# The first experts' tokens in one chunk and three, and a new order of the work, in a five-layer block kernel

### What is the reference?

```python
x = x + 0.5 * L0_ffn(layernorm(x))     # "F1": 8 experts, top 2, width 512, silu(x Wg) * (x Wu) @ Wd
x = x + L0_attn(layernorm(x))          # "A": gated recurrence over each sequence, 192 channels
x = x + 0.5 * L0_ffn(layernorm(x))     # "F2": the same weights as F1
x = x + 0.5 * L1_ffn(layernorm(x))     # "G1": 16 experts, top 4 within 2 of 4 groups, width 128
x = x + L1_attn(layernorm(x))          # "B": causal attention, 16 heads of 8, with a bias by distance
x = x + 0.5 * L1_ffn(layernorm(x))     # "G2": the same weights as G1
```

### What does the change do?

F1 and F2 are each done in a part of chunk 0 alone (15 blocks) and a part of chunks 1 to 3 (31 blocks), in place of two parts of 23. Each part has a `sorted_y` of its own; the parts of F1 and F2 with the same tokens share a `sorted_x`. The planner takes, of the pieces that could begin soonest on an engine, the one with the longest chain of work behind it, and `g_gate`, `g_up` and `g_down` stand 40 us back in this. Before, the pieces went by a fixed list, with the F blocks' pieces on ACT and DVE first.

The weights of G are loaded to a place of their own and no longer wait for the last block of F2, nor do the splitting of these weights, `g_wbc` and G1's products. F has tiles of its own for its hidden values (`f_gt`, `f_hid`), F's logits and the recurrence's projections are single f32 products where there were three f32r ones each, the recurrence's 2 x 64 last channels are packed into one product, and its gates and inputs are shorter pieces. The second set of PSUM banks for G's gate and up is used only in the last two chunks of G2; chunk 0 of G1 sums its experts in another bank. n_hi and n_lo hold two chunks instead of four. All of x is loaded ahead of the weights.

```diff
...
-PARTS = [(0, 1), (2, 3)]
-PART_OF = {c: h for h, cs in enumerate(PARTS) for c in cs}
-TILES = [list(range(TI * cs[0], TI * cs[-1] + TI)) for cs in PARTS]
+FLAG = 1
+XN = 2
+
+
+
+PARTS = dict(F1=[(0,), (1, 2, 3)], F2=[(0,), (1, 2, 3)])
+JF = [(s, h) for s in ("F1", "F2") for h in range(len(PARTS[s]))]
+CHUNKS = [PARTS[s][h] for s, h in JF]
+JOB_OF = {(s, c): j for j, (s, h) in enumerate(JF) for c in PARTS[s][h]}
+TILES = [list(range(TI * cs[0], TI * cs[-1] + TI)) for cs in CHUNKS]
 MOST = max(len(tiles) for tiles in TILES)
 BK = [(2 * len(tiles) * P + E0 * (P - 1)) // P for tiles in TILES]
 GK = [-(-n // 4) for n in BK]
 FPAD = 4 * max(GK)
-JF = [(s, h) for s in ("F1", "F2") for h in range(len(PARTS))]
-Q0, N0, M0 = ([sum(size[h] for _, h in JF[:j]) for j in range(len(JF) + 1)] for size in ([len(t) for t in TILES], BK, GK))
+Q0, N0, M0 = ([sum(size[:j]) for j in range(len(JF) + 1)] for size in ([len(t) for t in TILES], BK, GK))
+
+SORTS = len(PARTS["F1"])
+ROOM = [max(n for n, (s, h) in zip(BK, JF) if h == b) for b in range(SORTS)]
+ARRIVED = [sum(32 * len(TILES[i]) for i in range(j + 1) if JF[i][1] == JF[j][1]) for j in range(len(JF))]
 JG = [(s, c) for s in ("G1", "G2") for c in range(CH)]
 ATTENDS = range(2, 6)
+EARLY = (0,)
+DOUBLED = range(6, 8)
 DRAINS = (3, 7)
...
-BEGINS = dict(x0=6.5, x1=10., x2=32., x3=33., consts=4., smalls=16., wf=45., wg=60., zeros=25.)
+BEGINS = dict(x0=6.5, x1=7.5, x2=9., x3=10., consts=4., smalls=16., wf=32., wg=50., zeros0=10., zeros1=36.)
...
+    if stage in ("G1", "G2"):
+        j = JG.index((stage, c))
+        if j >= XN:
+            out[3][1].append(("g_up", E1 * (j - XN) + E1 - 1))
+    if stage == "B":
+        out[3][1].append(("f_down", N0[-1] - 1))
...
+        for i in range(3):
+            lane += [(("rec_project", c, i), [("ln_copy", "A", c), ("setup",)]),
+                     (("rec_gates", c, i), [("rec_project", c, i)] + [("rec_down", c - 1)] * (c > 0))]
+            if i:
+                k = i - 1
+                lane += [(("rec_keep", c, k), [("rec_gates", c, i)]), (("rec_half", c, k), [("rec_gates", c, i)]),
+                         (("rec_value", c, k), [("rec_half", c, k)]), (("rec_input", c, k), [("rec_value", c, k), ("rec_keep", c, k)]),
+                         (("rec_scan", c, k), [("rec_input", c, k)])]
+        lane += [(("rec_down", c), [("rec_scan", c, 0), ("rec_scan", c, 1)]), (("rec_add", c), [("rec_down", c)])]
...
-            [(("w_split", q), [("f_down", N0[-1] - 1), ("wg",)]) for q in range(4)]]
+            [(("w_split", q), [("wg",)]) for q in range(4)]]
...
-                     + ([("g_down", n - 4)] if n >= 4 else [last_f])))
+                     + ring("g_down", n, 4)))
     out.append(muls)
-    out.append([(("g_wbc", n), [("route_out", n // E1), last_f] + ring("g_weigh", n, 4)) for n in range(total)])
+    out.append([(("g_wbc", n), [("route_out", n // E1)] + ring("g_weigh", n, 4)) for n in range(total)])
...
+BONUS = dict(g_gate=-40., g_up=-40., g_down=-40.)
...
-                first = e in ("ACT", "DVE") and queue[0][0][0] in ("f_silu", "f_mul", "f_xcopy", "f_yout")
-                queues.append([(0 if first else 1, i), e, queue, 0])
-    queues.sort(key=lambda q: q[0])
...
-            pick.append(next(h for h in heads if h[0] <= soon))
+            pick.append(max((h for h in heads if h[0] <= soon), key=lambda h: (urgent[h[1][1][h[1][2]][0]] + BONUS.get(h[1][1][h[1][2]][0][0], 0.))))
...
-        n_hi = sb("n_hi", [P, TOK], f32r)
-        n_lo = sb("n_lo", [P, TOK], f32r)
-        a_hi = sb("a_hi", [P, CT], f32r)
-        a_lo = sb("a_lo", [P, CT], f32r)
+        aT = sb("aT", [P, 2, CT])
+        n_hi = sb("n_hi", [P, XN, CT], f32r)
+        n_lo = sb("n_lo", [P, XN, CT], f32r)
...
+        w_in, = early(("w_in", [P, E1, 2 * P], f32))
+        w_lo = sb("w_lo", [P, E1, 2 * P], f32r)
+        w_hi = sb("w_hi", [P, E1, 2 * P], f32r)
+        w_dn = sb("w_dn", [P, E1, P])
+        wbc = sb("wbc", [P, 4, CT])
...
+        def sum_of(j):
+            return pg[1][:, :] if j in EARLY else py[:, :]
...
-            def logits(stage, c, e, off):
-                pe.wait_ge(ln_hi, nth("ln_hi", stage, c))
-                pe.wait_ge(ln_lo, nth("ln_lo", stage, c))
+            def f_logits(stage, c):
+                pe.wait_ge(ws_in, 16)
+                pe.wait_ge(ln_copied, nth("ln_copy", stage, c))
+                take("pb", (f_lg, nth("f_lg", stage, c)))
                 for t in range(TI):
-                    s = slice(c * CT + t * P, c * CT + (t + 1) * P)
-                    last = mm3(pb[:, t * e:(t + 1) * e], n_hi[:, s], n_lo[:, s], ws_hi[:, off:off + e], ws_lo[:, off:off + e])
-                return last
-
-            def f_logits(stage, c):
...
+            def rec_project(c, i):
+
+                pe.wait_ge(ln_copied, nth("ln_copy", "A", c))
+                until = (rec_got, nth("rec_value", c, i - 1)) if i else (rec_sig, nth("rec_gates", c, 0))
+                take(("pa", "pb", "pg1")[i], until)
                 pe.wait_ge(setup_dve, 1)
-                pe.wait_ge(ln_hi, nth("ln_hi", "A", c))
-                pe.wait_ge(ln_lo, nth("ln_lo", "A", c))
-                m = 2 * c + k
-                take("pa", (rec_sig, 3 * m + 1))
-                take("pb", (rec_in, m + 1))
-                for i, bank in enumerate((pa, pb)):
-                    o = (2 * k + i) * P
-                    last = mm3(bank[:, :], ws_hi[:, o:o + P], ws_lo[:, o:o + P], a_hi[:, :], a_lo[:, :])
...
+            def vpad_clear():
+                pool.wait_ge(f_dmm, last_f)
                 link(nc.gpsimd.memset(vpad[:, :, :, :], 0.0))
-                nc.gpsimd.memset(vpad[:, :, :, HD:HD + 1], 1.0).then_inc(setup_pool, 1)
...
-                    dve.wait_ge(wg_in, 16 * 4)
-                    dve.wait_ge(f_dmm, last_f)
+                    dve.wait_ge(wg_in, 32 * 4)
                 s = slice(4 * q, 4 * q + 4)
-                src = wg[:, s, 0:2 * P]
-                link(nc.vector.tensor_copy(w_hi[:, s, :], src))
-                nc.vector.tensor_copy(w_dn[:, s, :], wg[:, s, 2 * P:3 * P])
-                tt(w_lo[:, s, :], src, w_hi[:, s, :].bitcast(f32), ALU.subtract).then_inc(w_split, 1)
+                link(nc.vector.tensor_copy(w_hi[:, s, :], w_in[:, s, :]))
+                tt(w_lo[:, s, :], w_in[:, s, :], w_hi[:, s, :].bitcast(f32), ALU.subtract).then_inc(w_split, 1)
...
+            def rec_half(c, k):
+                dve.wait_ge(rec_sig, nth("rec_gates", c, k + 1))
+                ts(value[k], value[k], 0.5, 0.5, ALU.mult, ALU.add).then_inc(rec_half_done, 1)
+
+            def rec_value(c, k):
+                dve.wait_ge(rec_half_done, nth("rec_half", c, k))
+                bank, bias = ((pb[:, :], bf_up[:, 0:1]), (pg[1][EH - P:P, :], bf_up[EH - P:P, 1:2]))[k]
+                stt(value[k], bank, bias, value[k], ALU.add, ALU.max).then_inc(rec_got, 1)
...
-            load_x(1)
+            sp.dma_start(ws[:, :], ws_d).then_inc(ws_in, 16)
+            for c in range(1, CH):
+                load_x(c)
             for dst, src in smalls:
                 sp.dma_start(dst, src).then_inc(smalls_in, 16)
             for e in range(E0):
                 sp.dma_start(wf[:, e, :], wf_d[e]).then_inc(wf_in, 16)
-            for c in range(2, CH):
-                load_x(c)
             for q in range(4):
-                sp.dma_start(wg[:, 4 * q:4 * q + 4, :].rearrange("p e n -> p (e n)"), wg_d[q]).then_inc(wg_in, 16)
+                s = slice(4 * q, 4 * q + 4)
+                src = wg_d[q].rearrange("p (e n) -> p e n", e=4)
+                sp.dma_start(w_in[:, s, :], src[:, :, 0:2 * P]).then_inc(wg_in, 16)
+                sp.dma_start(w_dn[:, s, :], src[:, :, 2 * P:3 * P]).then_inc(wg_in, 16)
             for name, *at in ORDER["SP"]:
                 mine[name](*at)
             sp.wait_ge(stored, 16 * CH)

...
```

More of the change, by code:

```diff
@@ L114, in banks @@
         taking, n = table is TAKES, piece[1]
-        second = n // E1 not in ATTENDS and n % 2
+        second = n // E1 in DOUBLED and n % 2
         if taking == (name in ("g_gate", "g_up")):
@@ L118, in banks @@
     if table is TAKES:
-        if name == "ln_turn" and piece[1] in ("A", "B"):
-            out += "H"
-        if name == "f_logits" and piece[2] == PARTS[PART_OF[piece[2]]][0]:
+        if name == "ln_turn":
+            out += "XY"[turned(*piece[1:])] if piece[1] in TURNS else "H" * (piece[1] == "B")
+        if name == "rec_project":
+            out += "abh"[piece[2]]
+        if name == "f_logits" and piece[2] == CHUNKS[JOB_OF[piece[1:]]][0]:
             out += "R"
-        if name == "f_down" and piece[1] == f_blocks_of(f_group_of(piece[1]))[0] or name == "g_down" and piece[1] % E1 == 0:
+        if name == "f_down" and piece[1] == f_blocks_of(f_group_of(piece[1]))[0]:
             out += "y"
-    elif name == "rec_project" and piece[2] == 1 or name == "att_v" and piece[2] == NB - 1:
+        if name == "g_down" and piece[1] % E1 == 0:
+            out += "yh"[piece[1] // E1 in EARLY]
```

(109 more changed lines are left out.)

248 lines of the change are left out of this document (123 added, 125 removed).

### Where does the old version spend its time?

How to read it: one execution, slowest core, us unless ns; L and a number is a source line. 1 busy time by engine, 2 the same in 40 slices (tenths; PEclk the granted TensorE clock), 3 DMA queues, 4 the chain that set the end, 5 groups by cost and what they waited for, 6 DMA issues and landing times.

```text
span 983.8 us, 16032 instructions
## 1 busy us (share of the span) xinstructions
PE 851.8 (87%) x5472; PEld 645.3 (66%) x5472; DVE 582.8 (59%) x1552; ACT 392.8 (40%) x642; POOL 326.0 (33%) x318
## 2 busy tenths in 40 slices
PE   3379999955999489837999899899989998999998
PEld 2279988855899489824665466566655665655665
DVE  4444457743777286568564377666786576747432
ACT  1034445422444145312434555345535544455332
POOL 1660061047103720074451232123323222233554
PEclk9999999986999699967998999899999999999999
DMA  9732120013111310212321111111111111222332
GB/s 338 283 97 66 36 84 20 22 49 100 40 36 41 110 38 27 67 46 75 102 91 33 43 56 44 45 54 56 44 56 47 52 55 41 58 66 76 121 122 71
DMA packets 60791, 71.59 MB, mean 73 GB/s; under 512 B 5908, under 2 KB 40228, under 8 KB 60712
## 3 DMA queue, kind: packets, MB, share of 16 engines
q1 hardware_dynamic: 50296, 58.73, 18.6%
q0 software_dynamic: 4096, 8.40, 2.8%
q10 hardware_dynamic: 6320, 3.43, 1.2%
HBM read 55.99 MB, written 14.55 MB: 72 GB/s over the span
## 4 chain that ended last, share of the span: by engine, by line
PE 41%; DVE 7%; ACT 2%; issue 2%; DVEq 0%
PE py L737 10%; PE pexp L808 2%; PE pmax L783 2%; PE pg L588 2%; PE pu L588 2%; PE pg L589 2%; PE pg L590 2%; PE pmax L785 2%; PE pc L823 2%; PE pu L590 2%; PE pu L589 2%; PE pexp L810 2%; PE pexp L588 1%; DVE mpad L1355 1%; PE pexp L590 1%
## 5 line engine op out<-in xcount | busy, mean ns | idle before, releaser
L1035 POOL TENSOR_TENSOR hid<-hid,wbc 128x512 f32<-128x512 f32 x128 | 164.8, 1289 | 326.0 <-DVE hid L1313 325.7
L737 PE MATMUL py<-hid,w_dn 128*128 128x512 f32 x256 | 134.6, 610 | 0.0
L884 ACT ACTIVATE gate<-pg 128x512 f32<-128x512 f32 x92 | 54.8, 596 | 141.9 <-PE pg L650 141.9
L1210 DVE TENSOR_TENSOR hid<-pu,gate 128x512 f32<-128x512 f32 x92 | 63.3, 688 | 81.3 <-ACT gate L884 52.6
L650 PE MATMUL pu<-xT,wcur 128*128 128x128 f32 x736 | 102.5, 284 | 5.0 <-DVE hid L1210 2.5
L650 PE MATMUL pg<-xT,wcur 128*128 128x128 f32 x736 | 104.0, 287 | 2.8 <-ACT xT L867 2.7
L1022 POOL DMA_INDIRECT yk<-sorted_y,slots x64 | 62.2, 971 | 131.3 <-DMA sorted_y<-yb 112.2
L678 PE MATMUL py<-wf,hid 128*128 x736 | 99.1, 278 | 0.9 <-DVE yb L1217 0.6
L650 PEld LDWEIGHTS pu<-xT,wcur 128*128 128x128 f32 x736 | 93.7, 199 | 7.8 <-issue 4.1
L650 PEld LDWEIGHTS pg<-xT,wcur 128*128 128x128 f32 x736 | 95.3, 202 | 5.0 <-ACT xT L867 4.2
L1313 DVE SCALAR_TENSOR_TENSOR hid<-pu,b,gate 128x512 f32<-128x512 f32 x96 | 71.8, 747 | 38.0 <-ACT gate L916 33.1
(11 more groups left out here) (229 smaller groups left out, 1638.1 us busy)
## 6 DMA issues: line engine op xcount, KB each, us to landing
wbc<-w_scr SPq DMA_DIRECT2D x128, 256.0 KB, 3.2
wf<-in_wf SPq DMA_DIRECT2D x8, 768.0 KB, 12.2
xb<-sorted_x SPq DMA_DIRECT2D x20, 256.0 KB, 3.0
sorted_y<-yb SPq DMA_DIRECT2D x20, 256.0 KB, 2.3
wg<-in_wg SPq DMA_DIRECT2D x4, 768.0 KB, 12.6
sorted_x<-mpad ACTq DMA_DIRECT2D x2, 1472.0 KB, 21.9
x<-in_x SPq DMA_DIRECT2D x4, 256.0 KB, 12.3
sorted_x<-n_tm,slots POOLq DMA_INDIRECT x64, 2.2
```

The lines of the kernel that those rows point to most:

```text
L737: nc.tensor.matmul(py[:, :], w_dn[:, i, :], hid[:, n % 4, :], start=False, stop=i == E1 - 1).then_inc(down_mm, 1)
L884: nc.scalar.activation(gate[:, n % 2, :], pg[0][:, :], ACT.Silu).then_inc(f_silud, 1)
L1035: nc.gpsimd.tensor_tensor(hid[:, n % 4, :], hid[:, n % 4, :], wbc[:, n % 4, :], ALU.mult).then_inc(weighted, 1)
L1210: tt(hid[:, n % 4, :], pu[0][:, :], gate[:, n % 2, :], ALU.mult).then_inc(f_muld, 1)
```

### What were the times without the change?

| | |
|---|---|
| median of 3 executions | 986.95 us (986.49 to 990.49) |
| the profiled execution | 985.59 us, span 983.8 us |
| TensorE (PE) busy | 851.8 us, 87% |
| VectorE (DVE) busy | 582.8 us, 59% |
| ScalarE (ACT) busy | 392.8 us, 40% |
| GpSimd (POOL) busy | 326.0 us, 33% |
| mean granted TensorE clock | 0.949 |

### What was predicted before the run?

TensorE was taken to bound the kernel, busy for 87% of the span, so the gain hung on filling idle time. The sum was 987 - 10 - 20 - 5 = 952 us, with a range of 926 to 978.

### Did it help?

Change in run time: -3.4%.

| | before | after |
|---|---|---|
| median | 986.72 us (984.23 to 990.49, 4 runs) | 953.67 us (from 952.78, 4 runs) |
| ratio to before, 95% interval | | 0.966 (0.962 to 0.970) |
| span of the profiled execution | 983.8 us | 952.0 us |
| PE busy | 851.8 us | 832.2 us |
| mean granted clock | 0.949 | 0.955 |

One of the four executions after took 2058.6 us; it is left out of the ratio, and the median of the other three is 953.52 us.

What follows compares the result with a forecast made beforehand.

Steps and rivals of the forecast that it cites:

- Start, -10 us: Start of F1: x ahead of the weights and only four tiles to scatter bring first blocks some 10 us earlier; gain 10 us.
- Middle, 0 us: F1 to F2's second part: one gap of about 34 us replaces those of 20 and 12 us; gain 0.
- the 85 us of sorting: Ahead of F2's second part: 24 gathers, recurrence, routing and 24 scatters for chunks 1 to 3 take some 85 us.
- the 51 us of blocks: F2's first part: 15 blocks at about 3.4 us each take 51 us, set against the sorting of chunks 1 to 3.
- Behind F2, -20 us: End of F2: chunk 0's G1 products fill most idle time around 410 to 475 us; with weights split earlier, gain 20 us.
- Clock and projections, -5 us: Fewer half-speed restarts of the clock and smaller projections give about 5 us.
- The strongest way to the other side: Routing three chunks before F2's second part grows the gap by 50 us, G1 cannot start in it; about 1000 us.

### Why was the prediction right in its sum and wrong in two of its steps?

The kernel went from 986.7 to 953.7 us, a ratio of 0.966 (0.962 to 0.970). The forecast was 952 us, as a sum of -10 us at the start, 0 in the middle, -20 behind F2 and -5 for clock and projections.

**The main cause** is the new order of the work. Put alone into the kernel before, it gave 963.99 us, 0.978 (0.974 to 0.981) of it, with 35.6 us less behind F's last product. Taken out of the change, it left 996.69 us, 43 us above the change and 1% above the kernel before: without it there is no gain at all. Part of what it does is seen on GpSimd. The old list issued all 16 gathers of F2's second part before it weighed the first expert of G1 (a multiply of 1.3 us for each expert). TensorE's down products and then its next gates hang on that weighing, and it got 41.8 us of work into the 65 us behind F2. In the new order gathers and weighings alternate, and it got in 55.7 us. So 14.0 of the 35.6 us are idle time that fell away in this stretch. Another 11.1 us are the same products at a higher granted clock (0.97 instead of 0.95), and 10.5 us of idle time fell away later in the kernel, which was not followed.

The order is not the whole of it. With the order in, parts of one and three chunks cost 31 us (the change with parts of two chunks took 922.15 us), and the rest of the change gained 42 us (963.99 to 922.15 us). Together these two leave some 10 us on top of the order's 23 to 24; both were run with the new order in.

**Start, -10 us: right.** It was expected that loading x first and scattering only four tiles would bring F's first product 10 us forward. It came at 46.5 instead of 56.7 us. With parts of two chunks in the same kernel it came at 53.0 us, so 6.5 us are the small part and 3.7 us the rest of the change.

**Middle, 0 us: wrong in size.** It was expected that one gap of about 34 us would replace gaps of 20 and 12 us. The gap was 48 us, from 273 to 321 us, and F took 13.0 us longer from its first to its last product, so that the start's gain was given back. The terms that failed are the 85 us of sorting and the 51 us of blocks that were to hide it. F1 ended at 188 us, and the sorted rows of F2's second part were there at 321.7 us: 134 us of sorting instead of 85. The 24 gathers of F1's last 12 tiles were issued until 227 us, the last chunk's recurrence was done at 268, its routing at 284, and only then came the 24 scatters, one every 1.27 us, 30.6 us in which TensorE ran no product. F2's first part took 85 us instead of 51, with the recurrence's products between its blocks on TensorE. So the sorting was 49 us longer than forecast, 34 us of that were hidden by the longer part, and the gap was 14 us longer. With both sorts in parts of two chunks, the rest of the change as it is, the kernel took 922.15 us: the new parts cost some 31 us in all. This too hangs on the order: with F1 alone in parts of two chunks (945.12 us), 19.4 us of idle time stood behind F1 because GpSimd's list had 16 gathers between the first four and the last four scatters of chunk 0.

**Behind F2, -20 us: right in sign, too small, and by the wrong cause.** It was expected that early weights and chunk 0's G1 products would fill the idle time. 34.6 us were gained there. With the weights split behind F2 again, the kernel took 957.58 us, 3.9 us more than the change, inside the overlap of their intervals. Chunk 0's first G1 product came at 413.6 us, with F2's last block, so it filled no gap ahead of that. The order, of which the forecast counted only the 40 us by which G1's products are held back, made the gain: alone it gave 35.6 us in this stretch, with G1's products still waiting for F2's last block.

**Clock and projections, -5 us: not settled in time.** TensorE's busy time fell by 19.6 us and its mean granted clock rose from 0.949 to 0.955. The traces tell what that is made of. With the order alone in the kernel before, the same products already kept TensorE 13.3 us less, at a clock of 0.961. The products with the weights of the logits, the routing and the recurrence's projections kept it for 42.5 us before (240 products) and 37.1 us after (184), 5.4 us less. What either is worth in the kernel's time no run shows. The three stages already account for the whole difference of the spans, so these us lie within them.

So the sum held by luck, as two misses cancelled: the middle was forecast 13 us too good, and the end 15 us too poor. The strongest way to the other side, that the gap would grow by 50 us and G1 couldn't start in it, came half true. The gap grew by 14 us over the forecast, and G1 couldn't start in it, because the 1.3 us of its layer norm on GpSimd, possible from 290.3 us on, stood behind the 24 scatters and came at 317.5 us.

**What stays open.** With the order in both, the kernel before took 963.99 us and the change with parts of two chunks 922.15 us. These 42 us belong to the rest of the change: the smaller recurrence pieces, the f32 projections, own tiles, banks and early loads. Of them only the early splitting of G's weights was tried by itself. The traces show where some of it lies. With the order alone in the kernel before, GpSimd's list has 10 gathers between the 16 scatters of F2's first part, which take 33.3 us and leave TensorE idle for 33.5 us; in the change with parts of two chunks the 16 scatters come first and take 20.0 us, and TensorE waits 10.8 us. Behind F's last product TensorE has 14.3 us less to do (496.1 against 510.5 us), as 27 of G's products are done ahead of it. Which of the changes led the planner to these places is not shown. Nor is it shown which part of the order matters: the longest chain first, the 40 us, or F's lost first place on ScalarE and VectorE.

### What carries over to other kernels?

When engines run fixed lists, look at which list the first useful work behind a phase stands in: here, with a queue of 16 short gathers ahead of the first 1.3 us multiply, TensorE stood idle for 23.3 of 65 us, and with the two alternating for 9.3. The same rule did harm elsewhere: with 10 gathers among them, 16 scatters took 33.3 us instead of 20.0, and TensorE waited for them. A sort that must be complete before its first block can run pays for its last routing and all its scatters at once; splitting it unevenly moves the start forward by the small part, and lengthens the exposed piece by the large one. Where a change has several parts, a sum that comes true says little of its terms: taking parts out of the new kernel and putting one into the old found a part that cost 31 us inside a gain of 33.

### What did the runs show of the hardware?

A scatter of 128 rows of 512 bytes keeps GpSimd for 0.97 us and the next one starts 0.30 us later, 1.27 us each; the chain of after has 2.24 us for its landing. The Trainium skill, in "DMA: Bandwidth & Descriptors", section "Anatomy of one DMA — SWDGE (gpsimd) path", gives a transfer issued by GpSimd a fixed part of about 2.0 us and bytes over 436 GB/s; an estimate by that page for these 64 KB is 2.15 us, and the trace agrees within 0.1 us.

In the trace of after the granted clock was 0.50 from 290 to 330 us. TensorE had no product from 290 to 320 us and was busy again for 9.4 of the last 10 us, and in the 10 us behind the clock was 0.96: the first products behind the gap ran at the lower level, 1.2 GHz. The Trainium skill says in "TensorE: Matmul & The Clock Gate", section "What's actually happening", that the slow clock is the default and that activity releases it. The gap agrees with it. The start does not, as recorded: with the new order alone TensorE had no product at all from 25 to 50 us, and the clock's record stands at 1.00 there, while 25 us as empty at 225 to 250 us stand at 0.50 (in both TensorE's busy time, the first number, is 0.00). The windows of that kernel:

```profile
25.00:50.00 25.00, 0.00 (x0) 0.00 (x0) 6.91 (x36) 1.15 (x2) 17.55 (x20) 1.00 0.73 284
...
225.00:250.00 25.00, 0.00 (x0) 0.00 (x0) 4.59 (x18) 0.00 (x0) 19.21 (x20) 0.50 0.17 52
```

Whether the clock was really free in the first stretch or only not yet recorded, these rows can't tell.
